# Own-key mask added by VectorE in the row maximum, and token rows loaded one step sooner

### Which function is being tuned?

```python
def _L0_attn_ref(x, w_qkv, b_qkv, scale, w_proj, b_proj):
    ...
    qkv = (x @ w_qkv + b_qkv).reshape(b, n, 3, h, d)
    q = qkv[:, :, 0]
    k = qkv[:, :, 1]
    v = qkv[:, :, 2]
    attn = jnp.einsum('bihd,bjhd->bhij', q, k) * scale[None, :, None, None]
    if n > 1:
        mask = jnp.zeros((n, n), dtype=bool).at[1:, 1:].set(jnp.eye(n - 1, dtype=bool))
        attn = jnp.where(mask[None, None], -jnp.inf, attn)
    attn = jax.nn.softmax(attn, axis=-1)
    out = jnp.einsum('bhij,bjhd->bihd', attn, v).reshape(b, n, c)
    return out @ w_proj + b_proj
...
h = h + _L0_attn_ref(_layernorm(h, axis=-1), L0_attn_w_qkv, L0_attn_b_qkv, L0_attn_scale, L0_attn_w_proj, L0_attn_b_proj)
```

### Which lines change?

The 24 mask products of an image (two for each head) go from TensorE's row scores. A table `own_mask` is made once; for each head VectorE runs two fused instructions, one per tile of 128 rows, which add the table to the PSUM scores, write the sum to a scratch tile and take the maximum, in the place of one reduction over both tiles. The rows of an image are loaded two steps ahead in place of one. The units e0 and m1 move one head later, VectorE's statistics of the next image move from head 2 to head 6, and GpSimd normalises after it has added the bias to the residual.

```diff
--- before.py
+++ after.py
@@ -13,6 +13,7 @@
 LN_EPS = 1e-5
 GATE_EPS = 1e-8
 MASK = -1e30
+LOWEST = -3e38
 BANK = 512
 
 
@@ -417,6 +418,8 @@
     k_st = [sb(f"a_kst{r}", [SROWS, H, PAD], BF16) for r in range(R)]
     v_st = [sb(f"a_vst{r}", [TP, T, H, STRIP]) for r in range(R)]
     mx = sb("a_mx", [TP, T - 1, H])
+    own_mask = sb("a_own_mask", [TP, T - 1, NT])
+    masked_sm = [[sb(f"a_masked_sm{a}{t}", [TP, NT], BF16) for t in range(T - 1)] for a in range(2)]
     mx_last = sb("a_mxl", [TP, NG])
     mx_wide = sb("a_mxw", [TP, H])
     m_hi = [sb(f"a_mhi{a}", [H // 2, PAD], BF16) for a in range(2)]
@@ -464,6 +467,7 @@
     exp_done = sem("a_exp_done")
     last_exp = sem("a_last_exp")
     masked = sem("a_masked")
+    mask_made = sem("a_mask_made")
     rd_done = sem("a_rd_done")
     h2_done = sem("a_h2_done")
     stored = [sem(f"a_stored{p}") for p in range(2)]
@@ -473,14 +477,14 @@
     CORE = ["m1", "s0", "s1", "s2", "x0", "x1"]
     FINISH = ["x2", "o0", "o1", "o2", "n0", "n1", "p0", "p1"]
     STAGES = [(FRONT, 0), (MAXIMA, 2), (CORE, 3), (FINISH, 4)]
-    BEFORE = [["t0"], ["e0"], ["s0", "m1"], ["q0"], ["o0"], ["o1", "o2"], ["x0"], ["n0", "n1"], ["s1"], ["p0"], ["x1"],
+    BEFORE = [["t0"], [], ["s0", "e0"], ["q0", "m1"], ["o0"], ["o1", "o2"], ["x0"], ["n0", "n1"], ["s1"], ["p0"], ["x1"],
               ["v1"]]
     AFTER = [["t1"], [], ["x2"], ["e1"], ["q1"], ["q2"], ["q3"], ["m0"], ["v0"], ["e2"], ["s2"], ["p1"]]
     ORDER = [u for pair in zip(BEFORE, AFTER) for units in pair for u in units]
     assert sorted(ORDER) == sorted(FRONT + MAXIMA + CORE + FINISH)
 
     NEEDS = {"o0": "x2", "o1": "x2", "o2": "x2", "n0": "o2", "n1": "o2", "p0": "n1", "p1": "n1"}
-    TOP_AT, STATS_AT, SPLIT_FROM = 1, 2, 7
+    TOP_AT, STATS_AT, SPLIT_FROM = 1, 6, 7
     HIGH_AT = 1
 
     class Step:
@@ -493,6 +497,7 @@
             self.core = self._img(k, r, 3)
             self.finish = self._img(k, r, 4)
             self.next = self._img(k, r, -1)
+            self.after_next = self._img(k, r, -2)
             self.next_finish = self._img(k, r, 3)
 
         def _img(self, k, r, back):
@@ -590,8 +595,8 @@
                     dma(dst, m[a][:, 0:NT], m_in[r][a])
 
             def step(st_):
-                if st_.next is not None:
-                    n, k, r = st_.next
+                if st_.after_next is not None:
+                    n, k, r = st_.after_next
                     wait(sp, hn_ready, T * (n - 1))
                     load_tokens(h_front[r % 2], n, hf_in[r % 2])
                 if st_.next_finish is not None:
@@ -616,7 +621,8 @@
                     dma(img[0:MAIN].rearrange("(t p) e -> p t e", p=TP), h_out[r % 2][:, 0:2, :], stored[r % 2])
                     dma(img[MAIN:NT], h_out[r % 2][0:LAST, 2, :], stored[r % 2])
 
-            load_tokens(h_front[0], 0, hf_in[0])
+            for n in range(2):
+                load_tokens(h_front[n], n, hf_in[n])
             steps(sp, step)
             for p in range(2):
                 sp.wait_ge(stored[p], 32 * (NI // 2))
@@ -629,6 +635,13 @@
             pool.wait_ge(pool_own, R + 1)
             for r in range(R):
                 nc.gpsimd.memset(v_st[r][:, :, :, D:D + 1], 1.0).then_inc(pool_own, 1)
+            nc.gpsimd.memset(own_mask[:], 0.0).then_inc(mask_made, 1)
+            pool.wait_ge(mask_made, 1)
+            for t in range(T - 1):
+                skip = 1 if t == 0 else 0
+                own = own_mask[:, t, t * TP + skip:(t + 1) * TP]
+                nc.gpsimd.affine_select(out=own, in_=own, compare_op=ALU.not_equal, fill=MASK, base=-skip,
+                                        pattern=[[-1, TP - skip]], channel_multiplier=1).then_inc(mask_made, 1)
             OWN = 2 * R + 1
             pool.wait_ge(pool_own, OWN)
             pool.nop().then_inc(cleared, 1)
@@ -692,8 +705,6 @@
                     mask_self(0, st_.core)
                 if st_.maxima is not None:
                     widen(1, st_.maxima)
-                if st_.next is not None:
-                    normalise(st_.next, st_)
                 if st_.finish is not None:
                     p, i = half(st_.finish)
                     pool.wait_ge(hr_in[p], 16 * LOADS * (i + 1))
@@ -701,6 +712,8 @@
                         last = nc.gpsimd.tensor_tensor(h_res[p][0:rows, t, :], h_res[p][0:rows, t, :],
                                                        bp_bc[0:rows, t, :], ALU.add)
                     last.then_inc(res_ready, 1)
+                if st_.next is not None:
+                    normalise(st_.next, st_)
                 if st_.core is not None:
                     mask_self(1, st_.core)
                 if st_.front is not None:
@@ -764,7 +777,7 @@
                 elif kind == "m":
                     n = (st_.core if j else st_.maxima)[0]
                     heads = slice(j * H // 2, (j + 1) * H // 2)
-                    pe.wait_ge(max_done, H * n + heads.stop)
+                    pe.wait_ge(max_done, 2 * (H * n + heads.stop))
                     pe.wait_ge(widened, NG * n + (3 if j else 2))
                     for t in range(T - 1):
                         pe.transpose(wb[0:H // 2, TILES[t]], mx[:, t, heads], ident[:, :])
@@ -794,13 +807,10 @@
                                              start=(f == 0), stop=(f == F2 - 1))
                 last.then_inc(work_ready, 1)
 
-            def scores(bank, left, right, rows, h, done, mask):
+            def scores(bank, left, right, rows, h, done):
                 for t in range(T - 1):
                     last = pe.matmul(bank[:, t, 0:NT], left[0:rows, h, TILES[t]], right[0:rows, h, 0:NT],
-                                     start=True, stop=not mask)
-                    if mask:
-                        last = pe.matmul(bank[:, t, TILES[t]], ident_bf[:, :], neg_diag[:, 0 if t == 0 else 1, :],
-                                         start=False, stop=True)
+                                     start=True, stop=True)
                 last.then_inc(done, 1)
 
             def step(st_):
@@ -810,15 +820,15 @@
                         wait(pe, exp_done, H * n + h)
                         if h % (H // 2) == 0:
                             pe.wait_ge(m_in[r][h // (H // 2)], 32 * (k + 1))
-                        scores(st, k_st[r], q_st[r], SROWS, h, st_ready, False)
+                        scores(st, k_st[r], q_st[r], SROWS, h, st_ready)
                     for name in BEFORE[h]:
                         unit(name, st_)
                     if st_.maxima is not None:
                         n, k, r = st_.maxima
                         if h == 0:
                             pe.wait_ge(stack_in[r], 16 * 12 * (k + 1))
-                        wait(pe, max_done, H * n + h)
-                        scores(sm, q_st[r], k_st[r], KROWS, h, sm_ready, True)
+                        wait(pe, max_done, 2 * (H * n + h))
+                        scores(sm, q_st[r], k_st[r], KROWS, h, sm_ready)
                     for name in AFTER[h]:
                         unit(name, st_)
 
@@ -1021,7 +1031,12 @@
                     if st_.maxima is not None:
                         n, k, r = st_.maxima
                         dve.wait_ge(sm_ready, H * n + h + 1)
-                        nc.vector.tensor_reduce(mx[:, :, h], sm[:, :, 0:NT], AX.X, ALU.max).then_inc(max_done, 1)
+                        wait(dve, max_done, 2 * (H * n + h - 1))
+                        settled(dve, sb_const)
+                        for t in range(T - 1):
+                            nc.vector.tensor_tensor_reduce(
+                                masked_sm[h % 2][t][:], sm[:, t, 0:NT], own_mask[:, t, :], 1.0, LOWEST,
+                                ALU.add, ALU.max, mx[:, t, h:h + 1]).then_inc(max_done, 1)
                     for name in AFTER[h]:
                         unit(name, st_)
                     if st_.front is not None and SPLIT_FROM <= h < SPLIT_FROM + 3:
@@ -1030,6 +1045,7 @@
                         statistics(st_.next)
 
             dve.wait_ge(cleared, 2)
+            dve.wait_ge(mask_made, T)
             statistics((0, 0, 0))
             dve.wait_ge(weights_in, 16 * N_WEIGHTS)
             nc.vector.memset(w_st[0:THIRD, NL - 1, :].bitcast(F32), 0.0).then_inc(w_top_ready, 1)
```

### What does the profiler show before the change?

How to read it: one execution, slowest core, us unless ns; L and a number is a source line. 1 busy time by engine, 2 the same in 40 slices (tenths; PEclk the granted TensorE clock), 3 DMA queues, 4 the chain that set the end, 5 groups by cost and what they waited for, 6 DMA issues and landing times. The chain is left out here.

```text
span 4044.5 us, 93250 instructions
## 1 busy us (share of the span) xinstructions
PE 3572.2 (88%) x29731; PEld 2788.4 (69%) x29731; DVE 2760.5 (68%) x6558; ACT 1988.4 (49%) x3766; POOL 1754.9 (43%) x2133
## 2 busy tenths in 40 slices
PE   4995899898898988998988949999999999999998
PEld 4984555555555555555555529888888888888887
DVE  2554565566565666565565548888888888888886
ACT  4562444444444444444444445555555555555554
POOL 0002344444444444444444215555555555555554
PEclk9997898999999999999999869999999999999999
DMA  6653545455455455454454220000000000000000
GB/s 152 170 146 56 59 65 66 62 65 69 58 65 69 58 64 70 58 71 63 58 70 64 39 69 14 19 14 18 16 17 17 16 18 14 20 14 17 17 17 12
DMA packets 273472, 206.60 MB, mean 51 GB/s; under 512 B 25872, under 2 KB 269680, under 8 KB 269680
## 3 DMA queue, kind: packets, MB, share of 16 engines
q1 hardware_dynamic: 272144, 193.95, 31.3%
q10 hardware_dynamic: 1120, 9.63, 0.8%
HBM read 85.67 MB, written 36.47 MB: 30 GB/s over the span
## 5 line engine op out<-in xcount | busy, mean ns | idle before, releaser
L1024 DVE TENSOR_REDUCE a_mx<-a_sm 128x2 f32<-128x546 f32 x768 | 553.8, 721 | 392.2 <-PE a_sm L802 363.5
L1330 POOL TENSOR_TENSOR m_zl<-m_z,m_z_top 128x448 fp32r<-128x448 f32 x312 | 464.6, 1489 | 670.7 <-DVE m_z_top L40 670.7
L1383 PE MATMUL m_hid<-m_x_st,m_down_st 128*128 128x448 f32 x3120 | 697.5, 370 | 0.0
L872 ACT ACTIVATE a_p<-a_st 128x546 f32<-128x546 f32 x768 | 478.5, 623 | 275.7 <-PE a_st L799 252.3
L1383 PEld LDWEIGHTS m_hid<-m_x_st,m_down_st 128*128 128x128 f32 x3120 | 565.9, 189 | 40.5
L1463 ACT CAST m_zh<-m_z_top 128x896 fp32r<-128x896 f32 x312 | 294.6, 944 | 551.5 <-DVE m_z_top L40 551.5
L799 PE MATMUL a_sm<-a_kst,a_qst 96*128 96x273 bf16 x1536 | 376.7, 297 | 189.5 <-DVE a_mx L1024 186.8
L1225 PE MATMUL m_up_ps<-m_up_low,m_zh 128*112 128x192 f32 x2496 | 461.4, 266 | 78.0 <-POOL m_zl L1330 74.8
L1456 ACT ACTIVATE m_z<-m_hid,m_downb 128x448 f32<-128x448 f32 x624 | 383.6, 634 | 167.4 <-PE m_hid L1383 163.0
L1225 PE MATMUL m_up_ps<-m_up_high,m_zl 128*112 128x192 f32 x2496 | 449.6, 261 | 0.0
L1225 PE MATMUL m_up_ps<-m_up_high,m_zh 128*112 128x192 f32 x2496 | 449.3, 262 | 0.0
(11 more groups left out here) (170 smaller groups left out, 6640.7 us busy)
## 6 DMA issues: line engine op xcount, KB each, us to landing
a_qst<-a_parts SPq DMA_DIRECT2D x384, 102.4 KB, 4.6
a_kst<-a_parts SPq DMA_DIRECT2D x384, 102.4 KB, 5.4
t_pix<-x SPq DMA_DIRECT2D x42, 896.0 KB, 18.9
m_h<-mixed_scratch SPq DMA_DIRECT2D x39, 336.0 KB, 3.2
out<-m_y SPq DMA_DIRECT2D x39, 336.0 KB, 2.8
mixed_scratch<-a_ho SPq DMA_DIRECT2D x64, 192.0 KB
tokens_scratch<-t_tok ACTq DMA_DIRECT2D x14, 672.0 KB, 12.4
a_hf<-tokens_scratch SPq DMA_DIRECT2D x64, 96.0 KB
```

Of the source, the lines that this page charges most:

```text
L872: nc.scalar.activation(prob[h // HG][:, h % HG], st[:, :, 0:NT], ACT.Exp).then_inc(exp_done, 1)
L1024: nc.vector.tensor_reduce(mx[:, :, h], sm[:, :, 0:NT], AX.X, ALU.max).then_inc(max_done, 1)
L1330: nc.gpsimd.tensor_tensor(z_low[e % 2][:, 1, :], z[e % 2][:, 1, :], z_top[e % 2][:, 1, :], ALU.subtract).then_inc(z_low_rest, 1)
L1383: last = pe.matmul(o, left[:, i, :], right[:, j, :], start=(i == 0), stop=(i == NL - 1))
```

### How long did it take before?

| | before |
|---|---|
| median of 3 runs | 4034.31 us (4026.32 to 4051.77) |
| profiled execution | 4046.23 us, its span 4044.5 us |
| busy over the span | PE 88%, PEld 69%, DVE 68%, ACT 49%, POOL 43% |
| busy in 1300 to 1700 us (attention) | PE 360.4, PEld 223.2, DVE 242.7, ACT 189.3, POOL 178.3 of 400 us |
| granted TensorE clock, 1300 to 1700 us | 0.95 |
| DMA share, 1300 to 1700 us | 0.53 |

### What was predicted before the run?

TensorE, busy about nine tenths of the 29.27 us attention step, was taken to carry most of it. Gains of 0.7 and 0.8 us less 1.2 us leave 0.3 us per image, about 20 us: 4015 us, range 3960 to 4090.

### What happened to the run time?

New time over old: 1.0163, so slower.

The changed kernel takes 4102.79 us (median of 4 runs, 4100.28 to 4106.5) where the kernel before takes 4035.35 us: 1.0163 times as long, with a 95% interval of 1.0139 to 1.0187, so 1.6% slower. The profiled execution took 4101.22 us, its span is 4099.5 us.

A forecast was written before the change was run, and what follows sets the result against it.

The forecast's parts named there:

- the term for the mask products: Attention, TensorE: 24 mask products fewer per image, about 0.06 us each, 1.4 us of pace, 0.7 us counted as gain.
- The fused pair: Attention, VectorE: one 721 ns reduction becomes two, about 0.9 us or more together, costing 1.2 us per image.
- TensorE's waits behind VectorE's maximum: Attention: TensorE stands still mainly until the next masked-side score bank is reduced, 158.9 us over 57 images, 2.8 us per image.
- the early loads and the new order: Attention waits: 1.3 of 2.8 us given back, less 0.5 for the split of the maxima before head 3: 0.8 us.
- The net of 0.3 us per image: Attention step: the gains less the fused pair's cost leave 0.3 us per image, about 20 us less over 64 images.
- The way named to the slower side: VectorE: fused instruction 0.55 us, pairs of 1.1 us in eight heads, step 1.5 us longer, about 4115 us; slower over 1%: 0.28.

### Why was the prediction wrong?

The main cause of the measured outcome is the granted TensorE clock in the attention. The change left the step as long as it was, or 0.2 us shorter, when TensorE is granted 2.4 GHz (29.22 to 29.03 us, medians of the steps of one image that were granted 1.00 throughout, here called full-clock steps), and it more than doubled the time per step at 1.2 GHz, from 3.0 to 6.7 us, which costs 2.1 us per step in place of 1.0 (the mean step less the full-clock one). Two things in the change lower the clock together, and undoing either brings it back. With the mask products put back on TensorE beside the mask on VectorE, which only adds work, the clock from 600 to 2200 us rose from 0.90 to 0.98 and the time fell from 4102.8 to 4022.0 us. With VectorE's statistics and GpSimd's normalisation back where they had been, so that GpSimd comes in time to its mask of heads 4 to 7, it rose to 0.96 and the time fell to 3910.5 us; part of that is work, as said below. That the clock is a cause and does not merely go along is shown by the first of these, and by its opposite: with the same products taken out of the kernel that had only the new order and the early loads, the time rose from 3913.2 to 4042.1 us, though TensorE had less to do.

The step of the prediction that failed is the term for the mask products. It said: 24 products fewer are 1.4 us of TensorE's pace, of which 0.7 us per image are gained, and nothing is lost. The runs lead from the kernel before to the changed one in three moves. The new order (the later statistics and normalisation included) and the early loads alone took 126 us off (forecast 51). The fused pair, put in with the products kept, gave back 109 us of that (forecast 77). Taking the products out then cost another 81 us, 1.3 us per image, where 45 us were booked as gain: 0.4 us less work at full clock (29.42 to 29.03 us) and 1.7 us more for the clock (0.45 to 2.1 us). The other two misses together lie 43 us on the faster side; this one is 126 us on the slower side and turns the forecast gain of 20 us into the measured loss of 67 us. Taken in the other order, products first, their removal cost 129 us and the pair 61 us; the sign stays.

The second term missing from the sum is the new place of the statistics and of GpSimd's normalisation, which now runs just ahead of GpSimd's mask. The prediction put nothing against it. With the pair in and the products out it cost 192 us (3910.5 to 4102.8 us); putting only the masks ahead of the normalisation won 180 us of that back (3922.5 us).

How the clock falls can be seen in a stretch of the changed kernel: start, duration, engine, instruction, and the idle time before it with its releaser.

```profile
1719.73 2.04 POOL L662 TENSOR_SCALAR a_hn<-a_hf,a_mm,a_rstd 128x192 f32<-128x192 f32 x3 [0.49 <-POOL a_rstd L656]
...
1721.64 2.47 DVE L1008 TENSOR_TENSOR a_qkr<-a_qk,a_parts 96x1092 f32<-96x1092 f32 x1
1721.74 1.23 POOL L673 TENSOR_SCALAR_AFFINE_SELECT a_p<-a_p 128x508 f32<-128x508 f32 x2
...
1722.94 1.26 POOL L678 TENSOR_TENSOR a_pl<-a_pl,off_diag 128x17 f32<-128x17 f32 x1
...
1724.35 2.05 PE L790 MATMUL a_work<-a_p,a_vst 128*32 128x273 f32 x16 [1.47 <-POOL a_pl L678]
...
1726.32 1.13 PE L794 MATMUL a_work<-a_pl,a_vst 17*32 17x273 f32 x8
```

VectorE's second split (of the rows into high and low parts, an instruction over 1092 numbers) begins at 1721.64 while GpSimd is still normalising; GpSimd goes on with the mask, the split ends only after 2.47 us, and GpSimd's small product, 0.22 us by itself, now takes 1.26 us behind the split. TensorE's x products (exponentials times v) wait 1.47 us for it and then run at the lower clock: 2.05 and 1.13 us. The 5 us before them and the 5 us after, in the windows view:

```profile
1719.35:1724.35 5.00, 3.39 (x30) 2.43 (x30) 4.09 (x8) 1.64 (x3) 4.47 (x6) 0.96 0.31 61
1724.35:1729.35 5.00, 5.00 (x36) 2.05 (x36) 2.94 (x11) 1.13 (x3) 2.09 (x1) 0.50 0.93 95
```

The same stretch with the order and loads alone, where the mask products are on TensorE, and its x products:

```profile
1704.98:1709.98 5.00, 3.94 (x35) 3.02 (x35) 3.99 (x5) 1.93 (x5) 4.36 (x7) 1.00 0.22 50
1709.98:1714.98 5.00, 5.00 (x52) 2.75 (x52) 3.75 (x7) 1.78 (x5) 2.43 (x3) 1.00 1.13 109
```

```profile
1709.98 1.13 PE L790 MATMUL a_work<-a_p,a_vst 128*32 128x273 f32 x16 [1.02 <-POOL a_pl L678]
1711.04 0.66 PE L794 MATMUL a_work<-a_pl,a_vst 17*32 17x273 f32 x8
```

In the changed kernel the clock fell during the wait (0.96 over the first 5 us, 0.50 over the next). With the order and loads alone TensorE was busy for 3.94 of the 5 us, not 3.39, the clock stayed at 1.00, and the same products took 1.13 and 0.66 us. One stretch decides nothing, though; the same 3.39 us elsewhere in the changed kernel left the clock where it was:

```profile
842.33:847.33 5.00, 3.39 (x29) 2.43 (x29) 4.09 (x8) 1.64 (x3) 4.46 (x6) 1.00 0.30 61
847.33:852.33 5.00, 4.55 (x46) 2.29 (x47) 3.55 (x14) 1.63 (x4) 2.08 (x1) 1.00 0.88 93
```

Over all of them the picture is firmer. From 600 to 2200 us the changed kernel has 52 such waits for the mask, and behind 16 of them the clock was below 1.00 in the next 5 us; with the products put back it was 7 of 51, with order and loads alone 4 of 53, and with the products out and the plain reduction kept 33 of 52. How long the clock stays down differs too. Of the 335 us that the changed kernel spends at 1.2 GHz in that window, 246 us follow these 16 waits, and 14 of the 16 lasted 17 us. With the products put back, 6 of the 7 lasted 3.4 us. In the kernel before, which has no such wait, the clock falls behind TensorE's waits for VectorE's maximum, and 43 of its 45 stretches last 3.4 us. Most of the clock's cost is thus the late mask from GpSimd meeting a TensorE with less to do: the clock falls around the wait, and stays at 1.2 GHz for long.

The Trainium skill, page TensorE: Matmul & The Clock Gate, section Part 1: The HAM clock gate, says that a monitor sets the clock by how busy the engine has been recently; these counts agree. Its section A second HAM failure mode: psum-queue depth-cycling tells of a kernel in which TensorE idles so often and briefly that the clock swings, which fits the changed kernel, where TensorE is 87% busy and no wait from 600 to 2200 us is longer than 1.55 us. What exactly the chip looks at, these runs do not show.

That GpSimd and VectorE hold each other up is shown by durations: the split took a median of 2516 ns over the 64 images and 1282 at least in the changed kernel, and 1323 ns on average once the masks were put ahead of the normalisation. The Trainium skill, page SBUF — State Buffer, section Who interferes with whom, says that a VectorE instruction with two SBUF inputs contends with a GpSimd instruction that reads SBUF, and that the shared ports work as an exclusive lock. The trace agrees: both inputs of the split are in SBUF, GpSimd's mask, which began 0.10 us after the split, ended at 1722.97, and the split ended 1.14 us later, at 1724.11, not far from the 1.28 us that it takes alone. By these records it was the instruction that began first, the split, that waited. The fused instruction has one input in PSUM, and it stays between 422 and 450 ns throughout.

Point by point:

- TensorE's waits behind VectorE's maximum were 2.8 us per image, and the early loads and the new order should give back 0.8 of it: too small. Order and loads alone took 126 us off, 2.1 us per image, of which 1.4 at full clock and 0.7 from the clock; from 600 to 2200 us TensorE's wait for the maximum went from 155.0 to 31.0 us. The statistics' wait for a transfer, 174.4 us from 600 to 2500 us, is gone.
- Mask products, 1.4 us of TensorE's pace, 0.7 us counted: as work the size was right. Taking them out of the kernel with the new order alone shortened the full-clock step from 27.85 to 27.06 us, 0.8 us. They were booked as pure gain, and that failed: the same removal raised the time at 1.2 GHz from 0.6 to 9.5 us per step, which cost more than four times the gain. The profile before showed a clock of 0.95, so the term was there to be priced.
- The fused pair was taken as 0.9 us against 0.721, and 1.2 us per image: near, but for another reason. A pair takes 0.81 us from start to end, since the second starts 0.36 us after the first, so the instructions themselves are only some 0.1 us longer. Put in the place of the plain reduction, with the new order and the products kept on TensorE, the pair lengthened the full-clock step by 1.57 us (27.85 to 29.42 us).
- The price of the later normalisation on GpSimd was left out of the sum. Putting the masks ahead of the normalisation gave 180 us, to 3922.5 us: 1.3 us per step at full clock and 1.5 us from the clock. With statistics and normalisation both where they had been it was 3910.5 us.
- The net of 0.3 us per image, 20 us in all, came out at 0.2 us per step if only full-clock steps are counted. That the sum of the work fits is in part luck: order and loads gave 1.4 us and not 0.8, the products 0.4 and not 0.7, and the pair cost 1.6 and not 1.2.
- The way named to the slower side was a fused instruction of 0.55 us, a step 1.5 us longer and 4115 us. The time is near the measured one by luck: the instruction takes 443 ns, and 1.5 us on 64 images are 96 us, so the working itself leads to 4130 us and not to 4115.

Part of the pair's price seems to lie ahead of it. The plain reduction behind another VectorE instruction and behind TensorE, with order and loads alone:

```profile
1710.45 0.73 DVE L1037 TENSOR_REDUCE a_mx<-a_sm 128x2 f32<-128x546 f32 x1 [0.23 <-DVE a_ho L989]
...
1718.89 0.73 DVE L1037 TENSOR_REDUCE a_mx<-a_sm 128x2 f32<-128x546 f32 x1 [0.22 <-PE a_sm L815]
```

and the fused instruction at the same two places in the changed kernel:

```profile
2008.98 0.45 DVE L1037 CUSTOM_DVE_ANT_0 a_masked_sm<-a_sm,a_own_mask 128x273 bf16<-128x273 f32 x1 [0.48 <-DVE a_ho L986]
...
2048.20 0.45 DVE L1037 CUSTOM_DVE_ANT_0 a_masked_sm<-a_sm,a_own_mask 128x273 bf16<-128x273 f32 x1 [0.47 <-PE a_sm L812]
```

The idle time is 0.25 us longer each time (0.48 for 0.23, 0.47 for 0.22). The change puts a wait for the maxima before and a semaphore instruction (`settled`) ahead of each pair; that either is the reason was not tried.

### What carries over to other kernels?

Where the granted clock is below 1.00 before a change, price the clock as a term of its own. Compare steps at full clock with the mean, and ask of every piece of TensorE work that is removed whether the step gets shorter or the engine only idler. TensorE work beside a wait can be worth keeping (81 us here), and a wait for another engine (here for a mask from GpSimd, late by 1.5 us) can cost twice, as waiting and through the clock. When GpSimd's work is reordered, look at what now stands beside VectorE's long instructions on two SBUF operands, and put there what nobody waits for.

### What did the runs show of the hardware beyond that?

TensorE was granted 1.2 GHz in stretches of 3.4 to 17 us in the attention of the changed kernel with no idle time of that length: in the 5 us in which the fall shown above began it was busy for 3.39 us, and its longest wait from 600 to 2200 us was 1.55 us. The same waits were followed by a lower clock in 16 of 52 cases with the mask products gone and in 7 of 51 with them there. A fused add-and-maximum over 273 numbers appears as two instructions, 443 ns and a read of the accumulator of 82 ns, and the next one starts before that read has ended. With the mask on VectorE and nothing to hold the split up, the step took 27.71 us at full clock (statistics at head 2), against 27.85 us with the products on TensorE and the split held up. The former order with the plain reduction and the products on TensorE was not run, so what the mask part is worth in it stays open.
